# Float32 column-strip gate and up, scores ahead of V weighing, and a tile-wise last output

## The diff under test

Gate and up become float32 matmuls in column strips of 32, four pieces of 128 rows for each 128 hidden columns (`strips`), straight from `xT_ring`. The split of x, the largest-weight check that went with it and the float32r rounding of the weights go. In each step TensorE gives the scores of step n+1 before it weighs V for step n-1. All plans, the steps at which side work and VectorE's and ScalarE's shares of it are placed, are new. The last unit's projection and output are done tile by tile with whole matmuls in four freed score banks: VectorE prepares bias, gate and x ahead (`last_rest`), each 128x128 tile is transposed, projected and joined by itself, and the output is stored in two halves. `keep_warm` matmuls of the identity stand ahead of the first body and ahead of the last projection. The branch for unsafe weights (not taken here) loses its gated layer, and its flag is set and read earlier.

```diff
-PIECES = {"gate": 2, "up": 2, "kD": 1, "kT": 1, "qT": 1, "proj": T, "qkv": 3, "down": HC * T, "check": 1}
+PIECES = {"gate": T, "up": T, "kD": 1, "kT": 1, "qT": 1, "proj": T, "qkv": 3, "down": HC * T}
...
-QKV = [(0, "qkv", 0, 0), (1, "qkv", 0, 1), (1, "qkv", 0, 2)] + [
-    (2 + 3 * (t - 1) + k, "qkv", t, k) for t in range(1, T) for k in range(3)]
-
-
-def ffn_from(step):
-
-    return (halves("gate", step)[:4] + [(step + 4, "gate", 2, 0), (step + 4, "gate", 2, 1)]
-            + spread("proj", 0, (2, 2), step + 5) + halves("up", step + 7))
-
-
-FIRST_PLAN = Plan([(2, "kD", 1, 0), (3, "kT", 1, 0)] + whole("gate", 5) + [(10, "qT", 1, 0)] + whole("up", 12)
-                  + spread("down", 0, (2, 2, 1, 2, 2, 1, 2), 15)
-                  + [(22 + 2 * t + min(k, 1 if t < T - 1 else 2), "qkv", t, k) for t in range(T) for k in range(3)],
-                  None, (13, 15, 17), sums=((25, 0), (27, 1), (29, 2)), x_stats=11, x_rsqrt=(12, 13, 15, 15), x_norm=20,
-                  x_turn=(22, 23, 25, 26), x_parts=29)
-SECOND_PLAN = Plan(QKV + [(11, "kT", 2, 0)] + ffn_from(12) + spread("down", 0, (2, 2, 1, 2, 2, 1, 2), 25),
-                   3, (32, 35, 37), sums=((4, 0), (8, 1), (10, 2), (11, 3)), rms=(12, 14, 16, 18),
-                   k_turn=(21, 22, 24, 25), k_split=26, q_turn=(9, 10, 12, 13), q_split=17,
-                   x_stats=5, x_rsqrt=(6, 6, 6, 6), x_norm=27, x_turn=(28, 29, 30, 31), x_parts=30)
-PREP_PLAN = Plan(QKV + ffn_from(11) + spread("down", 0, (2, 1, 2, 1, 2, 1, 2, 1), 24),
-                 3, (30, 33, 35), sums=((4, 0), (8, 1), (10, 2), (11, 3)), rms=(12, 13, 14, 16),
-                 k_turn=(18, 20, 21, 24), k_split=25, q_turn=(2, 3, 3, 5), q_split=6,
-                 x_stats=9, x_rsqrt=(11, 11, 13, 13), x_norm=25, x_turn=(26, 27, 28, 29), x_parts=30)
-LAST_PLAN = Plan(halves("gate", 0) + spread("proj", 0, (1, 1, 1, 1), 6) + halves("up", 10)
-                 + spread("down", 0, (1,) * 12, 16), 3, (8, 12, 16), q_turn=(2, 3, 4, 5), q_split=7, x_parts=29)
-FINAL_PLAN = Plan(halves("gate", 0) + spread("proj", 0, (1, 1, 1, 1), 6) + halves("up", 10)
-                  + spread("down", 0, (1,) * 12, 16) + [(29, "check", 0, 0)], 3, (8, 12, 16))
-LAST_TANH_Y_GROUP, LAST_G2_STEP, W_MAX_STEP = 58, 30, 11
-Q1_STEPS = {4: (0, 1), 5: (2,), 6: (3,), 8: (4,)}
-X2_STATS_STEP, X2_NORM_STEP, X2_TURN, X0_PARTS_STEP = 9, 16, (17, 18, 18, 19), 2
-RMS2_STEPS = {1: (0, 1), 2: (2,), 3: (3, 4)}
+FIRST_PLAN = Plan(spread("kD", 1, (1,), 1) + spread("kT", 1, (1,), 2) + spread("gate", 0, (2, 2), 4)
+                  + spread("gate", 1, (1, 3), 6) + spread("gate", 2, (4,), 8) + spread("qT", 1, (1,), 9)
+                  + spread("up", 0, (4,), 11) + spread("up", 1, (2, 2), 12) + spread("up", 2, (4,), 14)
+                  + spread("down", 0, (1, 3, 1, 2, 2, 1, 1, 1), 15) + spread("qkv", 0, (1, 2), 23)
+                  + spread("qkv", 1, (1, 2), 26) + spread("qkv", 2, (1, 2), 28)
+                  + spread("qkv", 3, (2, 1), 30),
+                  None, (17, 26, 29), sums=((30, 0), (30, 1), (30, 2)), x_stats=4,
+                  x_rsqrt=(11, 11, 14, 16), x_norm=18, x_turn=(22, 24, 24, 27))
+SECOND_PLAN = Plan(spread("qkv", 0, (2, 1), 0) + spread("qkv", 1, (1, 1, 1), 2) + spread("qkv", 2, (3,), 5)
+                   + spread("qkv", 3, (1, 2), 6) + spread("kT", 2, (1,), 8) + spread("gate", 0, (4,), 10)
+                   + spread("gate", 1, (2, 2), 12) + spread("gate", 2, (1, 3), 14)
+                   + spread("proj", 0, (4,), 16) + spread("up", 0, (4,), 18) + spread("up", 1, (1, 3), 19)
+                   + spread("up", 2, (2, 2), 21) + spread("down", 0, (3, 1, 0, 2, 1, 2, 0, 2, 1), 23),
+                   11, (34, 36, 37), sums=((2, 0), (10, 1), (11, 2), (13, 3)), rms=(18, 19, 21, 22),
+                   k_turn=(25, 25, 25, 26), k_split=26, q_turn=(9, 11, 12, 13), q_split=14, x_stats=1,
+                   x_rsqrt=(4, 6, 6, 7), x_norm=21, x_turn=(23, 24, 26, 27), y_gate=12)
+PREP_PLAN = Plan(spread("gate", 0, (2, 2), 0) + spread("qkv", 0, (3,), 2) + spread("gate", 1, (4,), 3)
+                 + spread("gate", 2, (2, 2), 5) + spread("qkv", 1, (3,), 7) + spread("qkv", 2, (3,), 8)
+                 + spread("qkv", 3, (2, 1), 9) + spread("proj", 0, (1, 2, 1), 11)
+                 + spread("up", 0, (2, 2), 14) + spread("up", 1, (1, 0, 1, 2), 16)
+                 + spread("up", 2, (1, 2, 1), 20) + spread("down", 0, (2, 1, 0, 2, 1, 2, 1, 2, 1), 23),
+                 6, (7, 17, 18), sums=((9, 0), (11, 1), (11, 2), (11, 3)), rms=(12, 16, 17, 18),
+                 k_turn=(19, 21, 23, 24), k_split=26, q_turn=(1, 2, 4, 6), q_split=9, x_stats=2,
+                 x_rsqrt=(3, 5, 8, 13), x_norm=25, x_turn=(25, 25, 26, 30), y_gate=11)
+LAST_PLAN = Plan(spread("gate", 0, (1, 1, 2), 0) + spread("gate", 1, (4,), 3)
+                 + spread("gate", 2, (4,), 4) + spread("proj", 0, (1, 0, 0, 0, 3), 5)
+                 + spread("up", 0, (2, 1, 1), 10) + spread("up", 1, (2, 0, 0, 2), 13)
+                 + spread("up", 2, (2, 1, 1), 18)
+                 + spread("down", 0, (2, 1, 0, 0, 1, 2, 0, 2, 1, 1, 2), 21),
+                 8, (9, 18, 21), q_turn=(0, 3, 5, 5), q_split=5, y_gate=8)
+FINAL_PLAN = Plan(spread("gate", 0, (3, 1), 0) + spread("gate", 1, (4,), 3) + spread("gate", 2, (4,), 4)
+                  + spread("proj", 0, (1, 1, 0, 0, 2), 5) + spread("up", 0, (2, 0, 1, 1), 10)
+                  + spread("up", 1, (2, 0, 0, 0, 2), 14) + spread("up", 2, (2, 1, 1), 19)
+                  + spread("down", 0, (2, 1, 3, 1, 2, 2, 1), 22),
+                  3, (9, 12, 19), y_gate=8)
+LAST_TANH_Y_GROUP, LAST_G2_STEP = 62, 31
+Q1_STEPS = {0: (0,), 2: (1,), 3: (2,), 6: (3, 4)}
+X2_STATS_STEP, X2_NORM_STEP, X2_TURN = 9, 18, (18, 18, 20, 20)
+RMS2_STEPS = {2: (0,), 3: (1, 2), 4: (3,), 6: (4,)}
...
             run_bodies(body)
-            store_out(UNITS - 1)
-            sp.wait_ge(out_stored, (UNITS + 1) * 16)
             sp.wait_ge(k_stored, UNITS * K_STORED)
             sp.wait_ge(q_stored, UNITS * Q_STORED)
-            general_path(sp, run_general)
+            flag = flag_of(sp)
+            for h in range(2):
+                some = slice(h * T // 2, (h + 1) * T // 2)
+                sp.wait_ge(out_ready, UNITS - 1 + some.stop)
+                sp.dma_start(out_v[UNITS - 1][:, some, :], joined_x[:, some, :]).then_inc(out_stored, 16)
+            sp.wait_ge(out_stored, (UNITS + 2) * 16)
+            general_path(sp, run_general, flag)
 
...
-                    if (name, arg, piece) == ("gate", 0, 0):
-                        pe.wait_ge(x_split, i + 1)
                     w = w_ffn[:, 0 if name == "gate" else 1, arg * P:(arg + 1) * P]
-                    part = x_lo[:] if piece == 0 else x_hi[:]
-                    last = nc.tensor.matmul(misc_ap, w.bitcast(F32R), part.bitcast(F32R), start=piece == 0, stop=piece == 1)
+                    some = slice(piece * P, (piece + 1) * P)
+                    last = strips(misc[:, some], w, xT_ring[:, i % XT_SLOTS, some])
                 if piece == PIECES[name] - 1:
                     last.then_inc(filled, 1)
...
 
             def body(i, plan, jobs):
                 for n in range(STEPS):
+                    if n < STEPS - 1:
+                        score_step(n + 1, i)
+                    elif i < UNITS - 1:
+                        score_step(0, i + 1)
                     if n > 0:
                         weigh_v(n - 1, i)
                     elif i > 0:
                         weigh_v(STEPS - 1, i - 1)
-                    if n < STEPS - 1:
-                        score_step(n + 1, i)
-                    elif i < UNITS - 1:
-                        score_step(0, i + 1)
                     for name, arg, piece in plan.at(n):
                         piece_of(name, arg, piece, i, jobs)
 
             score_step(0, 0)
+            keep_warm(6, banks[:, 4, :])
             run_bodies(body)
             weigh_v(STEPS - 1, UNITS - 1)
+            keep_warm(8, banks[:, 4, :])
             for t in range(T):
-                piece_of("proj", 0, t, UNITS, LAST_JOBS)
+                pe.wait_ge(attn_ready, UNITS + t)
+                nc.tensor.matmul(banks[:, t, 0:D], attnT[:, t * P:(t + 1) * P], wproj[:], start=True, stop=True
+                                 ).then_inc(last_proj, 1)
             general_path(pe, run_general)
 
...
-            nc.scalar.activation(w_ffn[:].bitcast(F32R), w_int, ACT.Copy).then_inc(w_ready, 1)
+            nc.scalar.activation(w_ffn[:], w_int, ACT.Copy).then_inc(w_ready, 1)
...
-            def parts_of_x(u):
-
-                if u < 2:
-                    dve.wait_ge(xT_copied, u + 1)
-                x_t = xT_ring[:, u % XT_SLOTS, :]
-                nc.vector.tensor_copy(x_hi[:].bitcast(F32R), x_t)
-                dve.drain()
-                nc.vector.tensor_tensor(x_lo[:].bitcast(F32R), x_t, x_hi[:], ALU.subtract).then_inc(x_split, 1)
-                dve.drain()
-
...
-
-            def weight_check(jobs):
-
```

(125 more changed lines are left out.)

## The program it belongs to

```python
x = L0_attn_x                      # (4, 1024, 128) float32
xn = layernorm(x)                  # eps 1e-5
# attention, 16 heads of 8
qkv = xn @ Wqkv.T + bqkv
q, k = rms_norm(q, qn_w), rms_norm(k, kn_w)      # per head, eps 1e-6
attn = softmax(q @ k.T / sqrt(8))                # over 1024 keys
s = (attn @ v) @ Wproj.T + bproj
# gated layer, hidden width 384, integer weights times 1/127
h = silu(xn @ wg.T) * (xn @ wu.T)
g = silu(h @ wd.T)
out = x + s * g
```

## Where the time went without the edit

| | before |
|---|---|
| median time of 3 runs | 536.15 us (535.84 to 538.97) |
| the profiled execution's own time, its span | 539.39 us, 537.6 us |
| granted TensorE clock, mean | 0.981 |
| TensorE busy | 503.5 us (94%) |
| ScalarE busy | 501.2 us (93%) |
| VectorE busy | 331.6 us (62%) |
| exponentials, L974 | 512, 478.7 us busy, 7.0 us idle just before them |
| weighing V, L847 | 2048 matmul records, 273.8 us busy |
| scores, L830 | 1024 matmuls, 130.7 us busy |
| gate and up, L701 | 96 matmuls, 24.0 + 22.8 us busy |

### One profiled run, no edit

The page is one execution under the profiler, slowest core; times in us unless marked ns, Lnnn a source line. Parts: engine busy times, 40 slices in busy tenths (PEclk is TensorE's granted clock), DMA queues, the critical chain, the costliest instruction groups (busy, mean ns, idle before and its releaser), DMA issues.

```text
span 537.6 us, 12644 instructions
## 1 busy us (share of the span) xinstructions
PE 503.5 (94%) x4858; PEld 161.0 (30%) x4858; DVE 331.6 (62%) x921; ACT 501.2 (93%) x573; POOL 60.8 (11%) x181
## 2 busy tenths in 40 slices
PE   8888999999999999999999999999999999899982
PEld 5522332222333223323232233323232222222221
DVE  5776875777787688667877688755837421226023
ACT  1679999999999999999999999999999999999990
POOL 4310001200501010011301010010400000000000
PEclk9969999999999999999999999999999999999996
DMA  7056300003452012030342112030251300000000
GB/s 227 13 197 216 119 2 21 21 36 121 140 193 83 21 40 99 23 119 2 90 149 93 65 40 99 21 119 0 60 179 59 118 21 21 21 1 21 1 3 23
DMA packets 27586, 38.95 MB, mean 72 GB/s; under 512 B 2433, under 2 KB 11522, under 8 KB 27522
## 3 DMA queue, kind: packets, MB, share of 16 engines
q1 hardware_dynamic: 25936, 36.97, 20.8%
q10 hardware_dynamic: 1586, 1.13, 0.7%
HBM read 19.21 MB, written 18.87 MB: 71 GB/s over the span
## 4 chain that ended last, share of the span: by engine, by line
ACT 39%; issue 27%; PE 24%; DVE 8%; DVEq 1%; ACTq 0%; DMA 0%
ACT probs L974 38%; PE heads_o L847 10%; PE scores L830 5%; PE misc L653 3%; PE misc L701 2%; PE scores L774 1%; DVE post_room L1251 1%; DVE full L1095 1%; ACT tanh_y L909 1%; PE scores L658 1%; DVE tanh_gate L1198 1%; DVE gate L1205 1%; DVE joined_x L1256 1%; DVE post_room L1245 1%; DVE heads_t L1230 1%
## 5 line engine op out<-in xcount | busy, mean ns | idle before, releaser
L974 ACT ACTIVATE probs<-scores 128x1024 f32<-128x1024 f32 x512 | 478.7, 1085 | 7.0 <-PE scores L830 6.7
L847 PE MATMUL heads_o<-probs,v_ring 128*32 128x512 f32 x2048 | 273.8, 606 | 11.2 <-ACT probs L974 6.9
L830 PE MATMUL scores<-q_ring,k_ring 32*128 32x512 f32 x1024 | 130.7, 499 | 5.7 <-ACT probs L974 5.0
L830 PEld LDWEIGHTS scores<-q_ring,k_ring 32*128 32x128 f32 x1024 | 49.7, 183 | 222.0 <-ACT probs L974 179.9
L847 PEld LDWEIGHTS heads_o<-probs,v_ring 128*32 128x32 f32 x2048 | 42.7, 108 | 67.4 <-ACT probs L974 48.7
L1230 DVE STREAM_TRANSPOSE heads_t<-heads_o 128x512 f32<-128x512 f32 x32 | 22.9, 717 | 54.5 <-PE heads_o L847 54.3
L653 PE MATMUL misc<-w_ffn,gate 128*32 128x128 f32 x768 | 35.5, 281 | 0.7 <-DVE gate L1205 0.7
L578 POOL COPY v_ring<-v_all 128x32 f32<-128x32 f32 x128 | 24.9, 250 | 67.1 <-PE heads_o L847 57.5
L1095 DVE STREAM_TRANSPOSE full<-b_sq 32x128 f32<-32x128 f32 x96 | 29.0, 303 | 1.9 <-POOL b_sq L572 0.2
L1095 DVE STREAM_TRANSPOSE xT_ring<-g_all 32x128 f32<-32x128 f32 x96 | 29.1, 303 | 1.6
L653 PE MATMUL misc<-wqkv,xT_ring 128*32 128x128 f32 x576 | 29.0, 283 | 0.9 <-DVEq L1101 0.9
(11 more groups left out here) (143 smaller groups left out, 310.9 us busy)
## 6 DMA issues: line engine op xcount, KB each, us to landing
q_ring<-q_rows SPq DMA_DIRECT2D x31, 256.0 KB, 3.0
k_ring<-k_rows SPq DMA_DIRECT2D x30, 256.0 KB, 3.4
k_rows<-a_parts SPq DMA_DIRECT2D x8, 512.0 KB, 3.7
q_rows<-a_parts SPq DMA_DIRECT2D x8, 512.0 KB, 3.9
k_rows<-b_parts SPq DMA_DIRECT2D x8, 512.0 KB, 3.3
q_rows<-b_parts SPq DMA_DIRECT2D x8, 512.0 KB, 3.9
x_all<-in_x SPq DMA_DIRECT2D x8, 256.0 KB, 6.8
out<-joined_x SPq DMA_DIRECT2D x8, 256.0 KB, 2.4
```

What stands on the lines that cost most here:

```text
L830: last = nc.tensor.matmul(scores[:, (g + j // 2) % SRING, j % 2, :], k_ring[rows, q, t * P:(t + 1) * P].bitcast(F32R), q_ring[rows, q, :]. ...
L847: last = nc.tensor.matmul(heads_o[j * VW:(j + 1) * VW, :], v_ring[:, q, t, j, :], probs[:, (2 * n + j // 2) % PRING, j % 2, :], start=t == ...
L974: nc.scalar.activation(probs[:, g % PRING, :, :], scores[:, (i * GROUPS + g) % SRING, :, :], ACT.Exp, scale=SCORE_SCALE).then_inc(probs_re ...
```

## Measured

Faster: a run takes 1.0% less time than it did.

| | before | changed |
|---|---|---|
| median time | 536.0 us (535.84 to 538.97) | 531.19 us (529.75 to 531.69) |
| ratio of the times | | 0.9896 (0.9861 to 0.9931) |
| the profiled execution's own time, its span | 539.39, 537.6 us | 531.53, 529.5 us |

The kernel became faster by 1.0%. Over the whole study the unchanged kernel ran from 534.65 to 539.6 us, so its profiled execution is one of its longest, and the two spans differ by more (8.1 us) than the medians (4.8 us).

The account below looks back on a forecast made before the run. The prediction took TensorE and ScalarE together to bound the middle of the kernel. From 536.15 us it added 4.0 lost in units 2 to 6 and took off 1.5 for unit 1 and 2.2 at the end: 536.5 us, range 529 to 544.

Parts of the forecast that it names:

- The middle units can hardly get faster: Middle of the kernel: ScalarE was busy for 61.75 of 62.00 us, so hardly any time could be gained there.
- TensorE would be about as full as ScalarE: Middle units: strips add 1.8 us each, so TensorE needs 60.9 us against ScalarE's 61.75 in 62.
- Units 2 to 6 would lose 0.8 us each: Second to sixth unit: steps with up to four pieces overrun the spare time, 0.8 us lost in each, 4 us.
- The order can return a few microseconds at most: Step order: scores ahead of work that isn't urgent return at most the 7.0 us ScalarE lost just before exponentials.
- The first unit would return 1.5 us: First unit: with less VectorE work it returns 1.5 us.
- The end would return 2.2 us: End: last projection and output done tile-wise, with bias and x prepared before, save about 2.2 us.

## Afterwards

### Why the prediction was wrong

The kernel works its rows in 8 units, counted from 1, of 32 steps and 64 exponentials each. The forecast was 536.5 us, no change, from three terms: 4.0 us lost in units 2 to 6, 1.5 gained in unit 1, 2.2 gained at the end. Measured were 531.19 us and a ratio of 0.9896.

**The main cause of the gain is the new plans, that is, where VectorE's work stands against the banks that TensorE waits for.** With strips, end and warm-up changed and the new plans, but V still weighed first, the kernel took 0.9939 of the time of before; with the strips alone on the old plans it took 1.0051. Between the two lie 1.1%, 6.0 us, of which the new end is 1.3 to 1.8. The rest is the plans, the warm-up ahead of the loop, which was not tried by itself, and the weight check, whose work stood in the last unit. The traces of these two kernels say where it lies: units 3 to 7 of the 8, which neither warm-up, end nor check reaches, took 3.8 us less on the new plans (307.7 to 303.9 us), while unit 1 gained 2.9 us and unit 2 lost 2.7.

How the plans do it can be read from the starts of the 512 exponentials. Call one late when it starts at least 0.25 us later than it would right behind the one before, and leave out the first 16 and those with other work of ScalarE ahead of them. Such delays add up to 5.5 us in the trace of the kernel before and 2.1 in that of the changed one. For one of them the cause was shown alone: one exponential in each of units 3 to 6 started 0.40 to 0.45 us late, when TensorE waited for a bank that VectorE emptied only after a transposition of 1.24 us. With this one transposition moved by one step in the kernel before, these late starts went, units 4 to 6 fell from 61.28 to 60.86 us, and the time to 0.9978 (0.9957 to 0.9999). For the others (a late transposition of x, late K parts, a late gate, a late `heads_t`, the pass that frees the bank of the weighed V) the wait in the trace is the evidence, no run.

Point by point:

- **"The middle units can hardly get faster", as ScalarE was busy for 61.75 of 62 us.** This step failed. The changed kernel runs units 3 to 7 in 60.70 us each, where before they took 62.07, 61.28, 61.24, 61.29 and 60.84: 3.2 us. Exponentials that follow at once mostly start every 0.90 to 0.92 us, but each one's record lasts 1.01 us or more, so consecutive records overlap, and a start that is late by a tenth of a microsecond leaves no gap in busy time. In unit 5 one exponential starts 0.40 us late and shows as 0.24 idle, which is nearly all of the 0.25 us that ScalarE was idle there. So the busy share of 99.6% left room for 0.25 us, and the unit lost 0.54 (61.24 to 60.70). The Trainium skill ("Perfetto Trace Analysis", "Identifying the Most-Contended Engine") calls the occupancy of the Scalar engine a fair measure of how close one is to its limit. Here the measurement decides: 0.4% was idle, and 0.9% could be had, about the size of the whole effect.
- **TensorE would be about as full as ScalarE (60.9 us of need in a middle unit), as gate and up in column strips add 1.8 us a unit.** This step failed too, by its sizes. A piece was taken as 0.29 us from a record of two with its tail and a float32r matmul as 0.43 from start to start, where TensorE was waiting for ScalarE. The shortest distances from start to start in the two traces give 0.24 for a piece, 0.46 to 0.55 for two, 0.77 for three, 0.99 for four, so 0.22 for one more, and 0.34 for a float32r matmul. The strips add 24 x 0.22 - 12 x 0.34 = 1.2 us a unit, not 1.8, and a middle unit needs an estimated 45.8 + 52 x 0.22 = 57.2 us: 3.5 us of slack against 60.7. Hence steps of three and four pieces cost the middle units nothing that shows: they take the 60.70 us of unit 7, which has no QKV pieces.
- **Units 2 to 6 would lose 0.8 us each.** Only unit 2 lost (0.55 us); units 3 to 6 gained 3.1. The strips do cost when put alone on the old plans: 0.22 to 0.25 us in each of units 3 to 6 and 0.5% in all. On the new plans that cost no longer shows in these units.
- **The order can return a few microseconds at most.** This held in size: with the old order on the new plans the kernel is slower by 0.4%, 2.3 us. But not where it was thought, by letting scores go ahead of side work: middle units change by 0.1 us, unit 2 by 2.1, where a late `heads_t` holds up V and with it the scores, and the granted clock is 0.50 behind TensorE's idle time. And the order has no worth of its own: on the old plans it made the kernel 0.55% slower.
- **The first unit would return 1.5 us.** The two traces show 1.57 (65.49 to 63.92), and a single late start of 1.16 us, behind `heads_t`, is most of it; the cause named in the forecast, less VectorE work, was not shown: with the strips and without the split of x on the old plans unit 1 took 67.07 us. The number came out right by luck.
- **The end would return 2.2 us**, by work done per tile and ahead. The size was near; with the old end alone put back, the stretch behind the last exponential was 10.9 us against 9.07, 1.8 us, and the time 0.24% longer. But only 1.0 of it is the computation up to the last VectorE pass (6.88 against 5.89 us); the other 0.8 is a shorter wait for the last store, which the forecast didn't have, and whose cause was not shown. Read from the two profiled executions alone it would have been 4.0: before's had the last projection at the lower clock (0.50), 1.94 us for what took 1.08 in other kernels with the same end, and a longer wait behind the store, 5.29 us against 3.6 to 4.0. The forecast took the 1.94 us as if it belonged to the code.

### What to carry to other kernels

When an engine shows 99% busy, take the starts of its repeated instruction: the shortest distance is the floor, and a distance well above it has a wait or another instruction behind it, even where little or no idle time is shown. Then ask which in-order engine did something less urgent just before; one instruction group moved behind the job that frees a shared bank gave a middle unit 0.4 us, more than the 0.2 us that the new arithmetic cost it on the old plans. Cost a group of matmuls by the shortest start-to-start distance, not by a typical one, which has the other engine's waits in it, and don't size an end or a start from a single pair of profiled executions.

### What the runs showed of the hardware

- TensorE's clock fell behind idle times of one to two microseconds, but not behind each. In the changed kernel with V weighed first TensorE was idle for 0.89 us up to 110.50 and for 1.13 us up to 112.28, and the windows of 2 us from 110 us on show the granted clock of that stretch (us, busy PE, PEld, DVE, ACT, POOL, clock):

```profile
110.00:112.00 2.00, 0.66 (x4) 0.42 (x4) 1.78 (x6) 1.66 (x2) 0.61 (x1) 1.00 0.00 0
112.00:114.00 2.00, 1.72 (x8) 0.23 (x8) 1.60 (x5) 0.00 (x0) 0.00 (x0) 0.50 0.00 0
```

  The clock is at 0.50, 1.2 GHz, and eight V records took 1.94 us instead of 1.07. In the changed kernel idle times of 0.68 and 0.70 us at the same place left it at 1.00, and so did a single one of 1.15 us in the kernel before (up to 81.41). With scores first on the old plans single ones of 1.73 and 1.68 us were followed by 0.50. The Trainium skill ("TensorE: Matmul & The Clock Gate", "What's actually happening") names two levels, 1.2 and 2.4 GHz, and says that the throttled one is the default and activity releases it. The traces agree on the two levels: the granted clock is 0.50 or 1.00 in each of them, and nothing between.
- Two column-strip forms in a row overlap: V took 0.88 us to the start of strip pieces (changed kernel) and 1.00 to the start of scores (before); two pieces in turn took 0.46 to the start of V (before) and 0.55 to that of scores (changed).
- Consecutive exponentials of 128x1024 overlap in their records: they start every 0.90 to 0.92 us and last 1.01 us or more.
